# Seven-sweep graph kernel on one core: the first column of blocks right behind the first strip, four-tile products in sweeps 1 and 2, more slots at both ends, late stores

## What was changed

- After strip 0 and the block (1, 7) come the diagonal block (0, 0) for sweep 2 and then all seven blocks (s, 0), each for both sweeps ("column"). Their two results per strip are copied aside by ScalarE and added back by VectorE at the strip's end (`take_first_sum`, `keep_first`). The block (0, 1), which was held in its slots for sweep 2 ("early"), is now used in sweep 2's shared block. The row sums of column blocks are folded on their own.
- The posts of sweeps 1 and 2 use products of 64x64 tiles (`quarters`) in place of 128x64 ones; the transposes of the vectors are matmuls with the identity.
- 14 slots for 13; two more during the first strip and the columns, and one more from the middle of sweep 6 on, in memory that is free then.
- The stores of the output wait until the last unit of A has landed and are four instead of eight. The block (6, 7) comes after the diagonal block (7, 7), with the last strip's post half way through it.

```diff
-SLOTS = 13
+SLOTS = 14
...
+    block("alone", 1, T - 1, (0,))
+    post(1, 0)
+    block("alone", 1, T - 1, (1, 2, 3))
+    block("diag", 0, 0)
     for s in range(1, T):
-        rights = list(range(T - 1, s, -1))
-        lefts = list(range(s))
-        if s == 1:
-            block("alone", 1, T - 1, (0,))
-            post(1, 0)
-            block("alone", 1, T - 1, (1, 2, 3))
-            block("shared", 1, 0)
-            rights, lefts = rights[1:], []
-            block("diag", 0, 0)
-        else:
-            block("shared", s, 0, (0, 1))
+        block("column", s, 0)
+    for s in range(1, T):
+        rights = list(range(T - 1 if s > 1 else T - 2, s, -1))
+        lefts = list(range(1, s))
+        if s > 1:
+            first = ("alone", 2, rights.pop(0)) if s == 2 else ("shared", s, lefts.pop(0))
+            block(*first, (0,))
             post(1, s - 1)
-            block("shared", s, 0, (2, 3))
-            lefts = lefts[1:]
+            block(*first, (1, 2, 3))
+            if s - 1 in HELD:
+                block("diag", s - 1, s - 1)
         for n in range(max(len(rights), len(lefts))):
             if n < len(rights):
                 block("alone", s, rights[n])
-            if n == 0 and s > 1 and s - 1 in HELD:
-                block("diag", s - 1, s - 1)
-                if s == 2:
-                    block("early", 0, 1)
             if n < len(lefts):
...
                 if s > 1 and u == 0 and q == 0:
                     post(k, s - 1)
-                    if k == 2:
-                        turn(2, s)
+                if s > 1 and u == 0 and q == 2 and k == 2:
+                    turn(2, s)
...
-    for r in range(1, T - 1):
+    for r in range(1, T - 2):
         block("lower", r, T - 1)
         post(7, r - 1)
     block("diag", T - 1, T - 1)
+    post(7, T - 3)
+    block("lower", T - 2, T - 1, (0, 1))
+    post(7, T - 1)
+    block("lower", T - 2, T - 1, (2, 3))
     post(7, T - 2)
-    post(7, T - 1)
...
+    SPARE = SLOTS
+    free_at.append(done(("shared", 6, T // 2, 0, 0)))
+    LATE_STRIP = T // 2
+    EXTRA = (SLOTS + 1, SLOTS + 2)
+    free_at += [-SLOTS - 2, -SLOTS - 1]
+    slot_no, landing, had_slot, loads_in = {}, {}, {}, [[] for _ in free_at]
     for key in loads:
-        slot_no[key] = c = free_at.index(min(free_at))
+        in_time = done(last_use[key]) <= unit_no["column", 1, LATE_STRIP, 0, 0]
+        slot_no[key] = c = min((c for c in range(len(free_at)) if in_time or c not in EXTRA),
+                               key=lambda c: free_at[c])
         free_at[c] = done(last_use[key])
         had_slot[key] = loads_in[c][-1] if loads_in[c] else None
         loads_in[c].append(key)
...
+            def keep_column(s):
+                act.wait_ge(unit_done, block_done("column", 1, s, 0))
+                to = partial[:, 1, s, :]
+                if s == 1:
+                    nc.scalar.activation(to, column_bank(s, 1), ACT.Copy).then_inc(partial_kept, 1)
+                    return
+                if s == LATE_STRIP:
+                    act.wait_ge(rows_added, max(rows_at[key] for key in rows_at
+                                                if key in slot_no and slot_no[key] in EXTRA))
+                nc.scalar.activation(column_sum(s), column_bank(s, 0), ACT.Copy).then_inc(
+                    column_kept, 1)
+                nc.scalar.activation(to, column_bank(s, 1), ACT.Copy).then_inc(column_kept, 1)
...
-            for s in range(T):
-                tiles = slice(strip(7, s) * NT, (strip(7, s) + 1) * NT)
-                act.wait_ge(vec_ready, strips_before(SWEEPS + 1, s) + 1)
+            _, landed, count = slot_of(loads[-1])
+            act.wait_ge(landed, count)
+            parts = [(0, 5), (5, 6), (7, 8), (6, 7)]
+            for lo, hi in parts:
+                tiles = slice(strip(7, hi - 1) * NT, (strip(7, lo) + 1) * NT)
+                act.wait_ge(vec_ready, T + posts_before(7, hi - 1) + 1)
                 act.dma_start(out[:, tiles, :], resid[:, tiles, :]).then_inc(out_stored, 16)
-            act.wait_ge(out_stored, 16 * T)
+            act.wait_ge(out_stored, 16 * len(parts))
...
+            def column(s, q):
+                slot, landed, count = slot_of(("column", 1, s, 0, q))
+                if q == 0 and s == 2:
+                    upto(sum_copied, 1)
+                elif q == 0 and s == 3:
+                    upto(folded, fold_no["diag", 1, 0, 0] + 1)
+                elif q == 0 and s > 3:
+                    upto(column_kept, column_kept_before(s - 1))
+                for g in range(2):
+                    vectors_of(1 + g, 0, q)
+                pe.wait_ge(landed, count)
+                for b in range(2):
+                    for g in range(2):
+                        goes_on = s == 1 and g == 0
+                        for i in range(NI):
+                            last = nc.tensor.matmul(
+                                column_bank(s, g)[i * D:(i + 1) * D, :], vecs[:, g, 2 * q + b, :],
+                                slot[:, b, i * BANK:(i + 1) * BANK],
+                                start=(q, b) == (0, 0) and not goes_on,
+                                stop=(q, b) == (NQ - 1, 1) and not goes_on, skip_group_check=True)
                 last.then_inc(unit_done, 1)
 
             def single(key, k, bank, col, opens, closes):
...
+                if k == 2:
+                    upto(post_ended, T)
+                    upto(tanh_ready, 2 * s)
                 for t in range(NT // 2):
-                    pair = vecs[:, (k - 1) % 2, i * NT + 2 * t:i * NT + 2 * t + 2, :]
-                    last = nc.tensor.transpose(turn_ps[:, t * P:(t + 1) * P],
-                                               pair.rearrange("p c d -> p (c d)"), ident[:, :])
+                    for c in range(2):
+                        last = nc.tensor.matmul(turn_ps[c * D:(c + 1) * D, t * P:(t + 1) * P],
+                                                vecs[:, (k - 1) % 2, i * NT + 2 * t + c, :],
+                                                ident[:, :], start=True, stop=True,
+                                                skip_group_check=True)
                 last.then_inc(turned, 1)
...
-            def quarters(rows, w):
+            def quarters(terms):
 
 
                 for t in range(NT // 2):
-                    for h in range(2):
-                        for i in range(2):
-                            part = slice(i * D, (i + 1) * D)
-                            last = nc.tensor.matmul(
-                                post_banks[h * D:(h + 1) * D, i, t * D:(t + 1) * D],
-                                rows[part, t * P + h * D:t * P + (h + 1) * D], weights[part, w, part],
-                                start=True, stop=True, skip_group_check=True)
+                    for n, (rows, w) in enumerate(terms):
+                        for h in range(2):
+                            for i in range(2):
+                                part = slice(i * D, (i + 1) * D)
+                                last = nc.tensor.matmul(
+                                    post_banks[h * D:(h + 1) * D, i, t * D:(t + 1) * D],
+                                    rows[part, t * P + h * D:t * P + (h + 1) * D],
+                                    weights[part, w, part], start=n == 0,
+                                    stop=n == len(terms) - 1, skip_group_check=True)
                 return last
 
...
-                    product([(src, WEIGHTS[1])]).then_inc(post_done, 1)
+                    upto(turn_copied, T)
+                    quarters([(src, WEIGHTS[1])]).then_inc(post_done, 1)
...
-                    last = product([(src, WEIGHTS[2]), (turned_sb[:, :], SECOND[2])])
+                    last = quarters([(src, WEIGHTS[2]), (turned_sb, SECOND[2])])
...
-                nc.vector.tensor_tensor(partial[:, 0, s, :], post_ps, partial[:, 0, s, :],
-                                        ALU.add).then_inc(post_ended, 1)
+                term = by_pair(partial[:, 0, s, :].rearrange("p (t d) -> p t d", d=D))
+                nc.vector.tensor_tensor(term, pairs_ps, term, ALU.add).then_inc(post_ended, 1)
+                if s > 1:
+                    keep_first(s)
+            def take_first_sum(s):
+                dve.wait_ge(unit_done, block_done("own", 1, s, s))
+                dve.wait_ge(post_done, s)
+                bank = shared_ps[s % 2][:, 0, :]
+                if s == 1:
+                    nc.vector.tensor_copy(sum_sb[:, :], bank).then_inc(sum_copied, 1)
+                    return
+                dve.wait_ge(column_kept, column_kept_before(s) + 1)
+                nc.vector.tensor_tensor(sum_sb[:, :], bank, column_sum(s), ALU.add).then_inc(
+                    sum_copied, 1)
+            def keep_first(s):
+                dve.wait_ge(unit_done, block_done("shared", 1, s, s - 1))
+                dve.wait_ge(column_kept, column_kept_before(s) + 2)
+                to = partial[:, 1, s, :]
```

(108 more changed lines are left out.)

62 lines of the change are left out of this document (29 added, 33 removed).

## The computation

```python
# x: 8192 x 64, A: 8192 x 8192, all float32
h = relu(layernorm(x))                       # layer 0: two products with A
for k in range(2):
    h = tanh(concat([A @ h, h], axis=1) @ W[k])
x = x + h
h = relu(layernorm(x))                       # layer 1: one product
x = x + 1.0 - 0.1 * h - 0.01 * sum(h * (A @ h), axis=1, keepdims=True)
h = relu(layernorm(x))                       # layer 2: three products with A * A
for Wj, bj in three_pairs:
    h = ((A * A) @ h) @ Wj.T + bj
x = x + h
h = relu(layernorm(x))                       # layer 3: one product, scaled by the degrees of A + I
d = (A.sum(axis=1) + 1) ** -0.5
return x + (d[:, None] * (A + I) * d[None, :]) @ h @ W3
```

## Where the time went without the edit

| | value |
|---|---|
| median of three runs | 3209.7 us (3209.17 to 3210.84) |
| the profiled execution: time, span | 3208.44 us, 3206.6 us |
| TensorE (PE) busy | 3161.4 us, 99% |
| VectorE (DVE) busy | 995.8 us, 31% |
| ScalarE (ACT) busy | 1118.7 us, 35% |
| DMA | 1160.78 MB, mean 362 GB/s |
| granted TensorE clock, mean | 0.999 |
| a block used for two sweeps on PE (L608, 64 records), in the chain of waits | 13.73 us |
| PE waits for a 1 MB unit of A at L631 | 27.6 us in 29 waits |
| DVE adds a unit to the row sums (L921), each | 2.29 us, 245 of them |
| DVE folds a strip's row sums (L929, L932, L934) | 1.23 + 1.25 + 1.22 us |

### One profiled run, no edit

One profiled execution on the slowest core, in us unless ns is written; L12 is line 12 of the kernel. 1 busy time (PEld: TensorE's weight loads), 2 busy tenths in 40 slices (PEclk: granted clock), 3 DMA queues, 4 the chain that ended last, 5 costly groups with the idle time before them and its releaser, 6 DMA issues.

```text
span 3206.6 us, 36493 instructions
## 1 busy us (share of the span) xinstructions
PE 3161.4 (99%) x15970; PEld 1081.2 (34%) x15970; DVE 995.8 (31%) x1540; ACT 1118.7 (35%) x896; POOL 28.2 (1%) x68
## 2 busy tenths in 40 slices
PE   7999999999999999999999999999999999999998
PEld 2333333333333333333333333333333333333332
DVE  2237988772247765221110000000000231110112
ACT  6100000000000005556586665576655443333320
POOL 0000000000000000000000000000000000000000
PEclk9999999999999999999999999999999999999999
DMA  9999999889878899988899988899888999999998
GB/s 405 399 399 421 419 421 382 333 307 362 328 281 326 338 355 403 335 330 330 304 383 350 352 330 307 316 390 353 329 328 303 368 397 400 402 407 409 405 409 365
DMA packets 160863, 1160.78 MB, mean 362 GB/s; under 512 B 17856, under 2 KB 18368, under 8 KB 19776
## 3 DMA queue, kind: packets, MB, share of 16 engines
q1 hardware_dynamic: 158544, 1153.77, 92.2%
q10 hardware_dynamic: 2160, 4.69, 0.4%
HBM read 1156.28 MB, written 2.10 MB: 361 GB/s over the span
## 4 chain that ended last, share of the span: by engine, by line
PE 94%; DMA 3%; ACT 2%; DVE 1%; issue 0%; POOL 0%; POOLq 0%; ACTq 0%; DVEq 0%
PE shared_ps L608 72%; PE sum_ps L631 14%; PE shared_ps L631 7%; DMA slots<-adj_units 3%; PE post_ps L687 1%; ACT vecs L466 1%; PE post_ps L700 1%; ACT partial L466 0%; DMA resid<-x_rows 0%; ACT slots L466 0%; PE post_ps L670 0%; ACT row_fold L466 0%; PE post_ps L738 0%; ACT slots L554 0%; DVE small L773 0%
## 5 line engine op out<-in xcount | busy, mean ns | idle before, releaser
L608 PE MATMUL shared_ps<-slots,vecs 128*64 128x512 f32 x10720 | 2318.9, 592 | 1.2 <-ACT slots L554 0.7
L554 ACT ACTIVATE slots<-slots 128x2048 f32<-128x2048 f32 x544 | 1033.5, 1909 | 890.7 <-PE shared_ps L608 557.6
L608 PEld LDWEIGHTS shared_ps<-slots,vecs 128*64 128x64 f32 x10720 | 767.3, 137 | 1513.9 <-issue 1502.8
L921 DVE TENSOR_TENSOR slots<-slots 128x2048 f32<-128x2048 f32 x245 | 561.3, 2291 | 105.8 <-DMA slots<-adj_units 84.0
L631 PE MATMUL sum_ps<-slots,vecs 128*64 128x512 f32 x2144 | 472.7, 593 | 3.9 <-POOL slots L444 3.1
L631 PE MATMUL shared_ps<-slots,vecs 128*64 128x512 f32 x1472 | 332.3, 599 | 27.9 <-DMA slots<-adj_units 27.6
L899 DVE TENSOR_TENSOR sum_sb<-shared_ps,partial 128x512 f32<-128x512 f32 x35 | 24.2, 691 | 1048.5 <-PE shared_ps L608 1048.5
L631 PEld LDWEIGHTS sum_ps<-slots,vecs 128*64 128x64 f32 x2144 | 152.7, 137 | 304.3 <-issue 294.3
L890 DVE TENSOR_TENSOR partial<-sum_ps,partial 128x512 f32<-128x512 f32 x61 | 42.1, 691 | 641.3 <-PE sum_ps L631 489.3
L631 PEld LDWEIGHTS shared_ps<-slots,vecs 128*64 128x64 f32 x1472 | 103.1, 138 | 242.1 <-issue 186.5
L504 ACT ACTIVATE partial<-shared_ps 128x512 f32<-128x512 f32 x7 | 4.2, 599 | 427.7 <-PE shared_ps L608 427.7
(11 more groups left out here) (76 smaller groups left out, 501.2 us busy)
## 6 DMA issues: line engine op xcount, KB each, us to landing
slots<-adj_units SPq DMA_DIRECT2D x1100, 1024.0 KB, 7.9
out_rows<-resid ACTq DMA_DIRECT2D x8, 256.0 KB, 7.1
resid<-x_rows ACTq DMA_DIRECT2D x1, 1536.0 KB, 10.7
weights<-w_pairs ACTq DMA_DIRECT2D x1, 384.0 KB, 8.2
resid<-x_rows SPq DMA_DIRECT2D x1, 256.0 KB, 4.0
resid<-x_rows ACTq DMA_DIRECT2D x1, 256.0 KB, 4.5
weights<-w_pairs ACTq DMA_DIRECT2D x1, 128.0 KB, 8.1
bias_sb<-bias_rows ACTq DMA_DIRECT2D x1, 96.0 KB, 12.9
```

The costliest lines, as they stand in the source:

```text
L554: nc.scalar.activation(slot, slot, ACT.Square).then_inc(squared, 1)
L608: last = nc.tensor.matmul(to[i * D:(i + 1) * D, g, :], vecs[:, (k - 1 + g) % 2, col * NT + 2 * q + b, :], slot[:, b, i * BANK:(i + 1) * BA ...
L921: nc.vector.tensor_tensor(row_sums[:, :, :], first, slot, ALU.add).then_inc(rows_added, 1)
```

## Measured

| | before | after |
|---|---|---|
| median | 3209.43 us (6 runs) | 3194.82 us (3194.14 to 3196.12, 6 runs) |
| span of the profiled execution | 3206.6 us | 3194.3 us |
| PE busy | 3161.4 us | 3157.9 us |
| PE idle (span less busy) | 45.2 us | 36.4 us |

A forecast was written before the change was run, and what follows sets the result against it. The prediction took TensorE to bound the kernel almost everywhere, idle for only 45 us. Start 7, products 7 and end 9 us sum to 23 us, giving 3187 us, range 3179 to 3200, with chance 0.90 of faster.

The forecast's parts named there:

- The end: "9 us": From 3160 us on, TensorE idled 3.3 and 11.2 us; about 5.5 us must stay, so 9 us gained.
- The six stores of that reckoning: At the end, six stores of 1.5 MB went out among the last loads, costing 3.7 us at 422 GB/s.
- the wait before the last product: At the end, the last post no longer waits behind another one, whose wait was 1.6 us.
- The products: "7 us": Posts of sweeps 1 and 2: 64x64 tiles save 10 us, plain-matmul transposes give 2 to 3 us back, net 7 us.
- That 0.4: Saving in us taken for each of the 24 product terms in sweeps 1 and 2, allowing for overlap of records.
- The start: "7 of the 9.4 us back": From 80 to 240 us, seven two-sweep blocks let loads get ahead; 7 of 9.4 us TensorE idle return.
- 36 us of new work: VectorE gets seven more folds of 3.7 us and fourteen additions, in stretches where it was busy 20 to 31 of 80 us.
- its way to the slower side: Sums and tanh queue behind VectorE's row sums, TensorE waits every strip, or slots free late; 3230 us if start gives nothing; slower 0.05.

## Looking back

### Why the prediction was right, and where its sum was wrong

The forecast was faster, 3187 us with a range of 3179 to 3200 us; the time is 3194.8 us. Direction and range hold, but the gain is 14.6 us instead of the 22 to 23 forecast. In the two traces, which lie 12.3 us apart, the end gave 0.9 us more than forecast, the small products 2 us less, and the start 9.6 us less: 7 us had been reckoned for it and it lost 2.6 us. The range held because it left 13 us on its slow side, not because the start came out.

*Main cause of the outcome.* The kernel gained at its end: from the first unit of sweep 6 on it takes 650.5 us instead of 660.4 us, because no store goes out among the last loads, two slots more bring these loads forward, and the last blocks come in another order. With stores, slots and order put back together that part took 660.1 us. Everything ahead of sweep 6 gave only 2.35 us in the traces: from 80 to 240 us 9.3 us of waits for data went, but the strip sum in its new place, behind VectorE's row additions, brought 7.9 us of waits and 2.9 us of slow clock.

*The end: "9 us".* Right: 9.9 us in the traces. With the stores put back early alone it gave back 2.7 us (3.7 had been reckoned, 1.5 MB at 422 GB/s), with the slots alone as before 4.7 us (3 to 6 reckoned), and about 2.2 us is left for the order of the last blocks, which was not undone alone. The six stores of that reckoning are right, though the row named for them holds another six: before the change stores left at 3145.0, 3152.6, 3160.3, 3169.0, 3180.0 and 3190.4 us, all before the last load had landed (3196.9 us), and the row has the last four of these and the two that came after it. TensorE's waits from 3100 us on fell from 10.1 us (4.7 + 3.1 + 1.6 + 0.7) to 1.6 us; the wait before the last product, which had been reckoned to go, fell from 1.6 to 0.8 us.

*The products: "7 us".* The mechanism was right and its size a little too large. In the timelines a two-term product holds TensorE for 1.09 us instead of 1.75 us, a one-term product 0.63 us instead of 0.87 us, a transpose 0.87 us instead of 0.59 us. Eight of each lie behind the first strip, where TensorE is busy: 8 x (0.66 + 0.24 - 0.28) = 5.0 us. The transposes cost 2.2 us, as reckoned; the products gave 7.2 us where 10 had been reckoned, 0.3 us a term and not 0.4. That 0.4 came from busy times, in which records overlap: four matmuls of one term before the change are recorded as 0.39 us, but the next four start 0.21 us after the first of them. The Trainium skill, "TensorEngine Tiling (Array Packing)", section "Tiling Modes", lists 64x64 as four independent tiles against two for 128x64, and these times agree in kind: a term of the same product takes 0.6 to 0.75 of its former time.

*The start: "7 of the 9.4 us back".* This step failed. The reckoning was that loads get ahead while TensorE works through seven two-sweep blocks, and that the waits for data behind the first strip go. They went: from 80 to 240 us TensorE's idle time fell from 9.3 us to 0.1 us (whether by these blocks or by the additional slots was not separated). But 10.2 us of idle time and 2.9 us of slow clock came in between 240 and 480 us, so with some 1.2 us less idle ahead of 80 us the start lost 2.6 us instead of giving 7. Together with the products this is what the traces show ahead of sweep 6 (5.0 - 0.9 - 2.9 + 1.2 = 2.4 us).

Most of that, 7.1 us in one piece, is TensorE waiting for the sum of strip 3. The change had moved that sum from ScalarE to VectorE, where it queued behind 24 row additions of 57.4 us. With nothing changed but the sum and its two additions taken ahead of the last four row additions and the row fold (strips 3 to 5), the kernel took 3184.5 us, a gain of 25.6 us over its own before: the wait went, the clock stayed full, and no wait for data came instead. So VectorE's order cost the change 10.8 us in its trace, 7.9 us of waits and 2.9 us of clock. With that out of the way the time is 2.5 us below the one forecast, and the part ahead of sweep 6 gained 2546.17 - 2532.15 = 14.0 us, the 7 + 7 us forecast for start and products together (the products gave 5.0 of them).

*Why the step failed.* The prediction weighed VectorE by its busy share between 80 and 240 us (20 to 31 of 80 us) and concluded that 36 us of new work would fit. It did fit there. What counted was another stretch and another measure: from 320 to 400 us VectorE was busy for 73 of 80 us already before, and the few tenths of a microsecond that the sum takes were put at the end of an in-order queue of 57 us, with a product of TensorE waiting on them. The prediction had named this mechanism as its way to the slower side ("sums and tanh of each strip queue behind VectorE's row sums"), at every strip and for 36 us. It came true at one strip in full and at a second for 0.7 us: strip 3 is the first whose one-sweep blocks are all added up, 24 units in a row (16 of one-sweep blocks, 4 of a shared one, 4 of the diagonal one), where strip 2 has four before its sum. These additions start only at 335.2 us, because VectorE first sits for 9.1 us before the fold of a diagonal block. TensorE goes through the same 24 units and the first of the next strip by 386.7 us, in 51.5 us, and VectorE needs 57.4 us for its additions alone.

*A smaller part* is 2.3 us of waits for units of A from 240 to 320 us. They follow a stretch, 160 to 240 us, in which the DMA moved only 366 GB/s instead of 421, and in which the queue of the loads waited 68.4 of the 80 us for TensorE to be done with a slot: the lead had reached what the slots hold. That the waits come from this is not shown, and whether more slots there would remove them was not tried.

### What to carry to other kernels

When a small instruction that the busiest engine waits for is moved to another engine, read what stands ahead of it in that engine's queue at that moment, not that engine's busy share: here 0.7 us of work arrived 10 us late behind additions that nobody was waiting for. Put such an instruction ahead of the bulk work, even where the engine then stands idle a little (3.2 us here). And where an idle stretch disappears, look for it in the next stage before counting it as won.

### What the runs showed of the hardware beyond what was expected

One wait of 7.1 us cost 10 us: the granted clock fell from full to 0.50 while TensorE waited and was back at 1.00 from 400 us on, TensorE having worked again since 393.8 us, and the matmuls behind the wait took up to 1113 ns instead of 592 ns, that is, part of them ran at 1.2 GHz and not at 2.4 GHz. The Trainium skill, "TensorE: Matmul & The Clock Gate", Part 1, says that the throttled clock is the default and activity releases it; the rows agree, since the clock fell while the engine stood idle and came back while it worked without a break.

The clock also differs between executions of one program. From 40 to 80 us, where the first strip is fed at the DMA's pace, the mean granted clock was 0.96 in the kernel after and in the three with parts of the end undone, and 1.00 with the sum taken ahead; up to there all five run the same program. The idle time does not tell them apart: from 60 to 65 us TensorE idled for 1.7 us with the stores early and the clock fell in the 5 us behind it (mean 0.66), and for 1.8 us with the sum taken ahead and it did not.

The stores put back early, 1.5 MB of them, cost 2.7 us and not the 3.7 us of their bytes. In both traces the last unit waits for its load, and counted from the first unit of sweep 6 its matmuls start 2.6 us later with the early stores (645.7 against 643.1 us), so the load itself came that much later; why not by the whole 3.7 us is open.
